# Token numbers of 32 bytes each, a plain table of weight loads, and four scatters moved forward

**Trace summary.** The page is one execution under the profiler, slowest core; times in us unless marked ns, Lnnn a source line. Parts: engine busy times, 40 slices in busy tenths (PEclk is TensorE's granted clock), DMA queues, the critical chain, the costliest instruction groups (busy, mean ns, idle before and its releaser), DMA issues. The chain is left out here.

```text
span 1619.8 us, 27374 instructions
## 1 busy us (share of the span) xinstructions
PE 1572.2 (97%) x7987; PEld 1287.5 (79%) x7987; DVE 1215.0 (75%) x2436; ACT 569.9 (35%) x1088; POOL 992.5 (61%) x1253
## 2 busy tenths in 40 slices
PE   8899999999999999999999999999999977999998
PEld 4788888888888888888888888878888856877886
DVE  7777778877887788778777877898787674665665
ACT  4333333333333333333333333333333332333433
POOL 2546666685567657766776676557654465765663
PEclk9999999999999999999999999999999998999999
DMA  7122333334333343333433343333433769699884
GB/s 237 49 94 92 118 118 127 127 132 150 128 128 119 118 144 118 118 118 118 144 125 131 130 149 125 131 119 117 146 116 106 248 218 279 192 385 372 305 314 181
DMA packets 135387, 258.57 MB, mean 160 GB/s; under 512 B 18519, under 2 KB 19297, under 8 KB 135242
## 3 DMA queue, kind: packets, MB, share of 16 engines
q1 hardware_dynamic: 118442, 222.62, 39.9%
q0 software_dynamic: 16800, 34.21, 6.3%
HBM read 321.00 MB, written 101.11 MB: 261 GB/s over the span
## 5 line engine op out<-in xcount | busy, mean ns | idle before, releaser
L784 DVE RECIPROCAL B<-B 128x512 f32<-128x512 f32 x64 | 214.6, 3353 | 2.2
L388 POOL TENSOR_SCALAR sa<-ss,hinv,ep 128x1 f32<-128x1 f32 x128 | 44.1, 345 | 240.0 <-ACT B L576 239.5
L402 POOL TENSOR_TENSOR F<-B,F 128x512 fp32r<-128x512 f32 x64 | 82.5, 1289 | 138.1 <-ACT F L598 138.1
L812 DVE SCALAR_TENSOR_TENSOR B<-B,nm,pO 128x512 f32<-128x512 f32 x64 | 47.8, 747 | 147.4 <-PE pO L1350 147.4
L473 POOL DMA_INDIRECT out_dram<-B,tab x91 | 94.4, 1038 | 90.7 <-DVE B L866 67.2
L433 POOL TENSOR_TENSOR R<-B,R 128x512 fp32r<-128x512 f32 x112 | 142.2, 1290 | 0.0
L428 POOL TENSOR_TENSOR B<-B 128x512 f32<-128x512 f32 x112 | 141.6, 1288 | 0.0
L1348 PE MATMUL pK<-R,F 128*128 128x512 f32 x256 | 107.0, 418 | 2.0 <-DVE F L744 2.0
L1348 PE MATMUL pG<-R,F 128*128 128x512 f32 x256 | 106.4, 416 | 1.4 <-POOL F L402 1.4
L1348 PE MATMUL pU<-R,F 128*128 128x512 f32 x256 | 106.4, 416 | 0.0
L1348 PE MATMUL pV<-R,F 128*128 128x512 f32 x256 | 101.5, 396 | 1.5 <-DVE B L758 1.5
(11 more groups left out here) (256 smaller groups left out, 4537.8 us busy)
## 6 DMA issues: line engine op xcount, KB each, us to landing
R<-pair_weights SPq DMA_DIRECT2D x93, 2048.0 KB, 12.3
pair_weights<-R SPq DMA_DIRECT2D x112, 512.0 KB, 3.9
B<-in_wm SPq DMA_DIRECT2D x112, 256.0 KB, 3.3
B<-pair_biases SPq DMA_DIRECT2D x93, 256.0 KB, 14.2
x_scratch<-B SPq DMA_DIRECT2D x64, 264.0 KB, 2.1
B<-in_x SPq DMA_DIRECT2D x64, 256.0 KB, 3.7
B<-in_xt SPq DMA_DIRECT2D x32, 256.0 KB, 3.8
XTB<-in_xt SPq DMA_DIRECT2D x32, 256.0 KB, 4.0
```

The lines of the kernel that those rows point to most:

```text
L388: p.tensor_scalar(sa[:, r, j:j + 1], ss[:, r, j:j + 1], hinv[:, 0:1], ep[:, r:r + 1], ALU.mult, ALU.add).then_inc(s[f"ra{j}"], 1)
L402: p.tensor_tensor(fr(3)[0], DD, fr(2)[1], ALU.subtract).then_inc(s["yl"], 1)
L784: v.reciprocal(DD, DD).then_inc(s["rec"], 1)
L812: v.scalar_tensor_tensor(out=X1[i % 2], in0=XX[i % 4], scalar=nm[:, r:r + 1], in1=pO[:, :], op0=ALU.subtract, op1=ALU.add).then_inc(s["x1" ...
```

**Old kernel.**

| what | value |
|---|---|
| median of three runs | 1619.06 us (1617.4 to 1620.33) |
| profiled execution, its own time | 1621.59 us |
| its span in the trace | 1619.8 us |
| TensorE busy | 1572.2 us, 97% |
| VectorE busy | 1215.0 us, 75% |
| GpSimd busy | 992.5 us, 61% |
| granted TensorE clock, mean | 0.993 |
| scatters of token numbers | 64, median 5.4 us to landing |
| weight loads issued | 93, 2048 KB each, median 12.3 us to landing |

**Computes.**

```python
def attn(x, w_qkv, w_swiglu, w_out):
    q, k, v = split(rms_norm(x) @ w_qkv.T, 3)
    q, k = rms_norm(q), rms_norm(k)
    w = exp(k); kv = w * v
    y = sigmoid(q) * cumsum(kv, axis=1) / (cumsum(w, axis=1) + 1e-6)
    u, g = split(y @ w_swiglu.T, 2)
    return x + (u * silu(g)) @ w_out.T

def ffn(flat, weight, bias, router_weight, router_bias):
    logits = flat @ router_weight.T + router_bias
    topk_idx = top_k(softmax(logits), 2)
    y = einsum('th,ehk->tek', flat, weight) + bias
    return take_along_axis(y, topk_idx).sum(axis=1)

x = x + attn(layernorm(x), w_qkv, w_swiglu, w_out)
x = x + ffn(layernorm(x), weight, bias, router_weight, router_bias)
```

**Patch.** Each token number takes 32 bytes in the scratch instead of 4. The scratch is therefore cleared by 40 transfers spread over the first tiles instead of 5 at the start, and the lists are read back as rows of 4096 bytes instead of 512. The table of loads holds the pair and the slot's offset as plain numbers; a load that isn't needed has 64 added to its pair, and the bound of the address makes the transfer skip, where a condition bit did so before. The blocks of B are renumbered, so that a bias lies in the block of its slot's number. The last four scatters of token numbers of the seventh block of tiles are sent behind the eighth early gather, before `yl(Z)`, instead of in the loop over the groups.

```diff
+WIDE = 8
+FILLS = 5 * WIDE
+SKIP = 64.0
...
-    ixd = nc.dram_tensor("token_scratch", [NP * STRIDE, 1], i32).ap()
+    ixd = nc.dram_tensor("token_scratch", [NP * STRIDE, WIDE], i32).ap()
...
-        X = [blk(0), blk(1), blk(2)]
-        WT, KVT, EQT, DD = blk(4), blk(5), blk(6), blk(7)
-        XT = [blk(3), sb("XTB", [128, 512])[:, :]]
+        X = [blk(6), blk(7), blk(0)]
+        WT, KVT, EQT, DD = blk(2), blk(3), blk(4), blk(5)
+        XT = [blk(1), sb("XTB", [128, 512])[:, :]]
...
+            def fill(n):
+                if n == 0:
+                    e.wait_ge(s["setup"], SETUP)
+                e.dma_start(ixd.rearrange("(n p j) o -> n p (j o)", n=FILLS, p=128)[n], zt).then_inc(dix0, 16)
...
-                code = e.value_load(tc[0:1, t:t + 1], min_val=0, max_val=NP * 16 - 1)
-                slot, new, pair = code & 7, (code >> 3) & 1, code >> 4
-                e.dma_start(Rf[:, bass.ds(slot * 4096, 4096)],
+                pair, at = e.value_load(tc[0:1, t:t + 1]), e.value_load(tw[0:1, t:t + 1])
+                e.dma_start(Rf[:, bass.ds(at, 4096)],
                             pwd[bass.ds(pair, 1), :, :].rearrange("o p n -> p (o n)"),
-                            cond=new, max_dma_last_dim=2048).then_inc(dwb[(t - 2) % 8], 16)
+                            bounds_check="skip_entire_dma", max_dma_last_dim=2048).then_inc(dwb[(t - 2) % 8], 16)
...
+                for n in range(4 * i - 4, 4 * i):
+                    if 0 <= n < FILLS:
+                        fill(n)
...
                 p.indirect_dma_start(ixd, bass.IndirectOffsetOnAxis(ap=pot[:, t:t + 1], axis=0),
-                                     tok[:, t:t + 1], None).then_inc(dscat[t // (ET)], 16)
+                                     tok[:, t:t + WIDE], None).then_inc(dscat[t // (ET)], 16)
...
                     gather(2 * (i - Z + 3))
                     gather(2 * (i - Z + 3) + 1)
+                if i == Z:
+                    while sent < BLK * (NB - 1):
+                        place(sent)
+                        sent += 1
             yl(Z)
...
-                v.tensor_copy(idf[0:nj, :], idi[0:nj, :]).then_inc(s["rt"], 1)
+                v.tensor_copy(idf[0:nj, :], idi[late].rearrange("p (c o) -> p c o", o=WIDE)[:, :, 0]).then_inc(s["rt"], 1)
...
-                at = pe.value_load(tw[0:1, J:J + 1], min_val=0, max_val=7) * 4096
+                at = pe.value_load(tw[0:1, J:J + 1], min_val=0, max_val=7 * 4096)
```

More of the change, by code:

```diff
@@ L82, in build_program @@
         SU = [blk(26), blk(27)]
-        tab = sb("tab", [128, 3 * NJ + 256])
+        tab = sb("tab", [128, 3 * NJ + 128])
         idx = tab[:, 0:NJ].bitcast(u32)
         tc, tw = [tab[0:1, (1 + n) * NJ:(2 + n) * NJ].bitcast(i32) for n in range(2)]
-        idi = tab[0:LATE, 3 * NJ:3 * NJ + 128].bitcast(i32)
-        idf = tab[0:LATE, 3 * NJ + 128:3 * NJ + 256]
+        idf = tab[0:LATE, 3 * NJ:3 * NJ + 128]
         XGA = sb("XGA", [128, 2 * ROW])
         zt = XGA[:, 0:448].bitcast(i32)
+        idi = [XGA[0:EARLY, 0:128 * WIDE].bitcast(i32), blk(18, 2)[0:LATE, :].bitcast(i32)]
         XG = [XGA[:, n * ROW:(n + 1) * ROW] for n in range(2)]
@@ L113, in build_program @@
         seg = sb("seg", [128, NP * BLK], bf16)
-        tok = sb("tok", [128, T], i32)
+        tok = sb("tok", [128, T + WIDE - 1], i32)
         trib = sb("trib", [128, 128], bf16)
@@ L238, in load_consts @@
             def load_consts():
-                e.wait_ge(s["setup"], SETUP)
-                for n in range(5):
-                    e.dma_start(ixd.rearrange("(n p j) o -> n p (j o)", n=5, p=128)[n], zt).then_inc(dix0, 16)
                 for o, i_ in ((wrs[:, :, :], wr.rearrange("(k p) e -> p k e", p=128)),
@@ L286, in load_run @@
                 slot = (6 + r) % 8
-                code = e.value_load(rc[0:1, r:r + 1], min_val=0, max_val=2 * NP - 1)
+                pair = e.value_load(rc[0:1, r:r + 1])
                 e.dma_start(Rf[:, slot * 4096:(slot + 1) * 4096],
[L289 to L292, removed]
+                            pwd[bass.ds(pair, 1), :, :].rearrange("o p n -> p (o n)"),
+                            bounds_check="skip_entire_dma", max_dma_last_dim=2048).then_inc(drun[r // 2], 16)
+                e.dma_start(blk(slot), pbd[bass.ds(pair, 1), :].broadcast_to([128, H]),
+                            bounds_check="skip_entire_dma").then_inc(drun[r // 2], 16)
             def load_pair(t):
@@ L310, in load_pair @@
                         e.wait_ge(s[name], T)
-                e.dma_start(B[:, bass.ds(((slot + 2) & 7) * 512, 512)], pbd[bass.ds(pair, 1), :].broadcast_to([128, H]),
-                            cond=new).then_inc(dwb[(t - 2) % 8], 16)
+                e.dma_start(B[:, bass.ds(at >> 3, 512)], pbd[bass.ds(pair, 1), :].broadcast_to([128, H]),
+                            bounds_check="skip_entire_dma").then_inc(dwb[(t - 2) % 8], 16)
             load_xt(0)
@@ L438, in place @@
                 if t == 0:
-                    p.wait_ge(dix0, 80)
+                    p.wait_ge(dix0, 16 * FILLS)
                     p.wait_ge(dconst[1], 176)
                 p.indirect_dma_start(ixd, bass.IndirectOffsetOnAxis(ap=pot[:, t:t + 1], axis=0),
-                                     tok[:, t:t + 1], None).then_inc(dscat[t // (ET)], 16)
+                                     tok[:, t:t + WIDE], None).then_inc(dscat[t // (ET)], 16)
             def read_ids(late):
@@ L448, in read_ids @@
                 p.wait_ge(s["rt"], rows_made[late])
-                p.indirect_dma_start(idi[0:nj, :], None, ixr,
+                p.indirect_dma_start(idi[late], None, ixr,
                                      bass.IndirectOffsetOnAxis(ap=rowi[0:nj, 0:1], axis=0)).then_inc(did[late], 16)
@@ L847, in bias_at @@
                     v.wait_ge(s["rt"], tab_done[1])
-                return ((v.value_load(tw[0:1, J:J + 1], min_val=0, max_val=7) + 2) & 7) * 512
+                return v.value_load(tw[0:1, J:J + 1]) >> 3
             def xb(J, at):
@@ L954, in slots_of @@
                 ready()
-                v.scalar_tensor_tensor(out=q4[:, 2, :], in0=c, scalar=-8.0, in1=runq[:, :],
+                v.scalar_tensor_tensor(out=c, in0=c, scalar=-8.0, in1=runq[:, :],
                                        op0=ALU.mult, op1=ALU.add).then_inc(s["rt"], 1)
@@ L958, in slots_of @@
                 ready()
-                v.scalar_tensor_tensor(out=q4[:, 1, :], in0=qnum[:, :], scalar=16.0, in1=q4[:, 2, :],
-                                       op0=ALU.mult, op1=ALU.add).then_inc(s["rt"], 1)
+                v.tensor_scalar(q4[:, 2, :], c, 4096.0, None, ALU.mult)
+                v.tensor_scalar(q4[:, 1, :], qnum[:, :], SKIP, None, ALU.add).then_inc(s["rt"], 1)
                 yield
@@ L1012, in table @@
                     yield
-                    v.wait_ge(dix0, 80)
+                    v.wait_ge(dix0, 16 * FILLS)
                     ready()
@@ L1074, in table @@
                     ready()
-                    v.scalar_tensor_tensor(out=ge, in0=qnum[:, :], scalar=0.5, in1=ge,
+                    v.scalar_tensor_tensor(out=ge, in0=qnum[:, :], scalar=-SKIP, in1=ge,
                                            op0=ALU.add, op1=ALU.mult).then_inc(s["rt"], 1)
@@ L1081, in table @@
                     ready()
-                    v.scalar_tensor_tensor(out=ge, in0=ge, scalar=2.0, in1=c,
-                                           op0=ALU.mult, op1=ALU.mult).then_inc(s["rt"], 1)
+                    v.tensor_tensor(ge, ge, c, ALU.mult).then_inc(s["rt"], 1)
                     yield
@@ L1113, in table @@
                 ready()
-                v.scalar_tensor_tensor(out=col, in0=c4[:, 3:4], scalar=8.0, in1=c4[:, 1:2],
+                v.scalar_tensor_tensor(out=col, in0=c4[:, 3:4], scalar=-SKIP, in1=c4[:, 1:2],
                                        op0=ALU.mult, op1=ALU.add).then_inc(s["rt"], 1)
@@ L1125, in table @@
                     ready()
-                    v.tensor_copy(rc[:, :], pX[0:1, 480:484]).then_inc(s["rt"], 1)
+                    v.tensor_scalar(rc[:, :], pX[0:1, 480:484], SKIP, None, ALU.add).then_inc(s["rt"], 1)
                 yield "table"
@@ L1628 @@
         "seg": give("c_seg", seg.reshape(128, NP * BLK).astype(bf)),
-        "tok": give("c_tok", (ar[:, None] + 128 * np.arange(T)[None, :]).astype(np.int32)),
+        "tok": give("c_tok", (ar[:, None] + 128 * np.arange(T + WIDE - 1)[None, :]).astype(np.int32)),
         "q80": give("c_q80", np.tile(STRIDE // 128 * q, (128, 1)).astype(bf)),
```

**Estimate beforehand.** TensorE, busy 97% of the span, was taken to bound the kernel. Moved scatters 2.7, wider numbers 1.0 and plainer table 0.3 sum to 4 us saved: 1615.1 us, range 1609.5 to 1620.0.

**Outcome.** The edit hardly moved the run time (+0.15%).

The kernel with the change takes 1622.69 us in the median of 36 runs (1620.14 to 1625.44); the kernel before, measured beside it, takes 1620.13 us in 37 runs. The ratio is 1.0015, with a 95% interval of 1.001 to 1.002: slower by about 2.4 us, where 4 us less were forecast.

The account below looks back on a forecast made before the run.

Parts of the forecast that it names:

- The step on the moved scatters: Passage from first to second layer: four scatters fit GpSimd's idle 6.93 us, VectorE's 2.66 us wait goes; about 2.7 us saved.
- The step on the wider numbers: Late scatters: GpSimd's 7.6 us wait is mostly hidden from TensorE; 1 us allowed, including for transfers sharing the engines.
- The wait for weights of 5.8 us: TensorE's longest weight wait passing from first to second layer; the 2.7 us gain was conditional on the weights following.
- the wait for the late scatters was hidden from TensorE: GpSimd's 7.6 us wait for the late scatters to land: most of it was said to be hidden from TensorE.
- The way named to the slower side: Larger lists and second register load delay weights; the 5.8 us wait takes the gain, grows 4 us: 1623 us; slower chance 0.14.
- The plainer table: Table of loads: saves register work that mostly hides behind the matmuls, put at 0.3 us.
- The longer clearing: Clearing of the scratch in the first layer: TensorE hides it; no size given.

**Why the prediction was wrong.**

The main cause: with 32 bytes a number, the read by which GpSimd fetches the late lists of token numbers is 71 rows of 4096 bytes instead of 512, and these 71 rows go through a single DMA engine. The read lands after 18.0 us, where it took 7.7 us, and TensorE waits 10.4 us for it, at a place where it did not wait before. With 72 rows read instead of 71, and nothing else changed, the read lands in 6.8 us, and the kernel takes 1610.74 us, 0.9952 of the time before, where the change alone gives 1.0015. That one row, which is never used, is worth 0.0063 of the time, about 10 us; TensorE takes the numbers 11.1 us sooner. With 128 rows the ratio is 0.9951. So neither the bytes nor the transfers asked for ahead make the difference, but the number of engines that carry the read: at the 26 GB/s of its end the 71 rows take about 11.2 of the 18.0 us, an estimate, and the 6.8 us that are left are what the read of 72 rows takes in all. The Trainium skill (DMA: Bandwidth & Descriptors, Why a DMA increments its semaphore by 16 and not by 1) says that a transfer runs on the largest number of engines up to 16 that divides the slowest dimension of both sides; 71 has no divisor in that range but 1, 72 has 12, and 128 has 16. The traces agree: the end of the read of 71 rows ran alone at 26 GB/s and 6.4% of 16 engines, about the part of one, and the reads of 72 and of 128 rows both landed in 6.8 us; how many engines carried those two no row shows.

Point by point:

- The step on the moved scatters: they fit into GpSimd's idle time, the output scatter goes 5 us earlier, VectorE's wait of 2.66 us for an output scatter goes with it, and 2.7 us come off. Right in the first half: the output scatter went at 1308.79 instead of 1314.55 us. That the move ended VectorE's wait isn't shown: with the four scatters put back VectorE doesn't wait at this place either. With them put back the kernel took 1624.05 us, a ratio of 1.0032 against 1.0015, so the move was worth about 2.8 us, with intervals that just touch. That this is near 2.7 is luck as far as the traces show: TensorE took the late numbers only 0.2 us later with the scatters put back, and where the rest came from stays open.
- The step on the wider numbers: they bring little, 1 us, and GpSimd's wait of 7.6 us for the late scatters is mostly hidden from TensorE. This is the step that failed. It looked at the scatters, and the read behind them was taken for free. The late scatters did get cheaper: GpSimd's wait for them fell from 7.6 to 0.4 us, and the read was issued at 1347.42 us, where it was issued at 1352.03 us with numbers of 4 bytes and the rest of the change. But the read landed after 18.0 us, where it took 7.7 us before and 8.1 us in that run; the numbers came 2.0 us later than before, and all that had been won up to there was lost. With numbers of 4 bytes and the rest of the change the kernel took 1617.69 us (0.9994): the width as it was made cost 1.0015 - 0.9994 = 0.0021, about 3.4 us. With the read of 72 rows it would have saved 0.9994 - 0.9952 = 0.0042, about 6.8 us.
- What brought TensorE 8.4 us earlier to the numbers isn't settled. The wait for weights of 5.8 us is gone in the kernel with the change, but also with numbers of 4 bytes, with the four scatters put back and with the old table, so no one of the three parts is shown to have ended it.
- That the wait for the late scatters was hidden from TensorE held of the kernel before, but only just. There VectorE finished the late numbers at 1363.49 + 0.23 = 1363.72 us, and TensorE took them at 1363.77 us. The wait for weights hid this chain: the group of products that it delayed ended only then, so by these rows earlier weights alone would have given next to nothing.
- The way named to the slower side: the second register load and the larger lists make the weights late, with 1623 us. The time was near by chance, the mechanism wrong: no wait for weights was left in this passage, and it was the list itself that came late.
- The plainer table at 0.3 us: not settled. With the old table and the rest of the change the kernel took 1624.7 us, a ratio of 1.0033 whose interval (1.0013 to 1.0054) holds the change's own 1.0015.
- The longer clearing, hidden by the first layer: right as far as the traces show. From 40 to 240 us the DMA engines moved 141 GB/s instead of 95, and TensorE was busy for 195.75 us of it in both.

**What to carry to other kernels.**

When a transfer is made wider, follow its data to the last reader: a cheaper write can turn into a dearer read, and what counts is when the reader gets it. Look at how many rows an indirect read has; 71 rows took 18.0 us on one engine and 72 took 6.8 us, so a row of padding can be the cheapest change there is. When two chains end at the same point within a fraction of a microsecond, as the weights and the token numbers did here, shortening one can show nothing until the other is shortened too.

**What the runs showed of the hardware that was not expected.**

- Scatters of 4-byte elements hold the DMA engines out of all proportion to their bytes: with the rest of the change alike, the engines moved 199 GB/s from 1340 to 1350 us with 4-byte elements and 370 GB/s with 32-byte elements, both at a share of 1.04.
- The count of rows showed on GpSimd too: its instruction for the late read took 1.84 us with 71 rows, of 512 bytes before and of 4096 bytes with the change, and 0.98 us with 72 rows and 0.99 us with 128 rows.
- SyncE got through weight loads that aren't needed faster with the plain table. Issues of 0.08 us, taken for the skipped ones, followed one another after 1306.84 - 1304.97 = 1.87 us before, and after 1305.97 - 1304.71 = 1.26 us with the change, although the change loads two registers for each group; with the old table and the rest of the change it was 1.91 us. What of it is the bound of the address against the condition bit, and what the unpacking of the old table's packed entries, no run separates. The timelines of SyncE, before and after:

```profile
1304.97 0.08 SPq L304 DMA_DIRECT2D R<-pair_weights  x1
1305.60 0.08 SPq L311 DMA_DIRECT2D B<-pair_biases  x1
1306.84 0.08 SPq L304 DMA_DIRECT2D R<-pair_weights  x1
```

```profile
1304.71 0.08 SPq L308 DMA_DIRECT2D R<-pair_weights  x1
1305.03 0.08 SPq L315 DMA_DIRECT2D B<-pair_biases  x1
1305.97 0.08 SPq L308 DMA_DIRECT2D R<-pair_weights  x1
```
